# Attention for a pair of heads: two key blocks turned in every second step, three places for turned probabilities, new orders of work

**Trace summary.** How to read it: one execution, slowest core, us unless ns; L and a number is a source line. 1 busy time by engine, 2 the same in 40 slices (tenths; PEclk the granted TensorE clock), 3 DMA queues, 4 the chain that set the end, 5 groups by cost and what they waited for, 6 DMA issues and landing times.

```text
span 1785.5 us, 31643 instructions
## 1 busy us (share of the span) xinstructions
PE 1660.2 (93%) x9536; PEld 1360.2 (76%) x9536; DVE 1432.1 (80%) x2315; ACT 1269.7 (71%) x2376; POOL 787.0 (44%) x715
## 2 busy tenths in 40 slices
PE   6899999999999999999997897789899799799998
PEld 4788888888888888888896787556457555467887
DVE  6688888888887878887886666888888788788996
ACT  4677767776777677777774554899995899694442
POOL 3544444444454444545442111059693089592000
PEclk9999999999999999999998999989999999899999
DMA  2000000000000000000000000023220122131000
GB/s 96 19 25 25 23 29 12 23 23 29 9 22 25 27 15 15 26 23 15 15 6 28 21 0 1 4 95 106 75 93 10 49 84 95 59 128 37 4 22 24
DMA packets 25088, 64.12 MB, mean 36 GB/s; under 512 B 2816, under 2 KB 8960, under 8 KB 24768
## 3 DMA queue, kind: packets, MB, share of 16 engines
q1 hardware_dynamic: 25024, 63.31, 10.8%
HBM read 60.94 MB, written 2.36 MB: 35 GB/s over the span
## 4 chain that ended last, share of the span: by engine, by line
PE 55%; POOL 16%; DVE 13%; issue 10%; ACT 4%; DMA 1%; POOLq 0%; DVEq 0%; ACTq 0%; SPq 0%
POOL m_h L2281 15%; PE ps L547 9%; PE ps L474 9%; PE ps L509 8%; PE ps L532 6%; PE ps L560 5%; PE ps L743 4%; PE ps L659 3%; PE ps L487 3%; PE ps L755 2%; PE ps L680 2%; PE ps L919 1%; PE ps L808 1%; DVE prob L1487 1%; DVE v_lo L1500 1%
## 5 line engine op out<-in xcount | busy, mean ns | idle before, releaser
L2281 POOL TENSOR_TENSOR m_h<-m_h,m_C 128x1024 f32<-128x1024 f32 x128 | 305.8, 2392 | 198.3 <-DVE m_h L2054 198.3
L2179 POOL TENSOR_SCALAR prob<-prob,rinv 128x128 f32<-128x128 f32 (+7 forms) x256 | 243.0, 952 | 226.8 <-DVE rinv L1528 217.5
L2054 DVE TENSOR_TENSOR_SCAN m_h<-m_y,ps 128x1024 f32<-128x1024 f32 x128 | 291.5, 2284 | 56.3 <-PE ps L874 46.3
L2172 POOL TENSOR_SCALAR prob<-prob 128x896 f32<-128x896 f32 (+7 forms) x256 | 203.1, 793 | 259.9 <-ACT prob L1005 230.7
L1494 DVE TENSOR_TENSOR pt_lo<-ps,pt_hi 128x512 fp32r<-128x512 f32 (+2 forms) x320 | 193.9, 606 | 117.6 <-ACT pt_hi L1018 115.6
L881 PE MATMUL ps<-m_h,ident 128*128 128x512 f32 x512 | 250.7, 613 | 9.8 <-POOL m_h L2281 9.8
L1011 ACT ACTIVATE prob<-prob,nmax 128x128 f32<-128x128 f32 (+7 forms) x256 | 197.3, 773 | 74.6 <-DVE nmax L1487 74.1
L1018 ACT ACTIVATE pt_hi<-ps 128x512 fp32r<-128x512 f32 (+2 forms) x320 | 169.6, 530 | 69.8 <-PE ps L532 67.8
L1356 ACT ACTIVATE m_u<-m_uT,m_bT 128x256 f32<-128x256 f32 x512 | 210.6, 494 | 11.7 <-PE ps L874 11.6
L1487 DVE CUSTOM_DVE_ANT_0 prob<-prob,bias 128x640 f32<-128x640 f32 (+7 forms) x256 | 210.3, 834 | 9.6 <-issue 7.1
L532 PE MATMUL ps<-ident,prob 128*128 128x128 f32 x1152 | 190.4, 274 | 5.5 <-POOL prob L2179 5.5
(11 more groups left out here) (244 smaller groups left out, 4036.6 us busy)
## 6 DMA issues: line engine op xcount, KB each, us to landing
m_C<-bc_dram SPq DMA_DIRECT2D x64, 512.0 KB, 3.6
wqk_raw<-wqk_in SPq DMA_DIRECT2D x16, 512.0 KB, 3.2
wv_raw<-wv_in SPq DMA_DIRECT2D x16, 256.0 KB, 2.6
wo_raw<-wo_in SPq DMA_DIRECT2D x16, 256.0 KB, 2.7
x<-x_in SPq DMA_DIRECT2D x2, 1024.0 KB, 6.8
q_raw<-wgu_in SPq DMA_DIRECT2D x8, 256.0 KB, 2.7
raw<-wgu_in SPq DMA_DIRECT2D x1, 2048.0 KB, 8.2
out<-x SPq DMA_DIRECT2D x8, 256.0 KB, 2.1
```

Of the source, the lines that this page charges most:

```text
L2054: nc.vector.tensor_tensor_scan(m_h[:, 2 * (v % 2) + e, :], m_da[:, 2 * (v % 2) + e, :], drive(e), 0.0, ALU.mult, ALU.add).then_inc(scan_do ...
L2172: nc.gpsimd.tensor_scalar(prob[:, at:at + n], prob[:, at:at + n], CLIP, -CLIP, ALU.min, ALU.max).then_inc(s_clipped, 1)
L2179: nc.gpsimd.tensor_scalar(prob[:, at:at + n], prob[:, at:at + n], rinv[:, k:k + 1], 1.0, ALU.mult, ALU.mult).then_inc(norm_done, 1)
L2281: nc.gpsimd.tensor_tensor(state, state, m_C[:, v, :], ALU.mult).then_inc(hc_done, 1)
```

**Starting point.**

| what | value |
|---|---|
| median of 3 runs | 1790.44 us |
| the profiled execution, its time and its span | 1787.45 us, 1785.5 us |
| one attention body (same matmul group at 360.52 and 419.24 us) | 58.72 us |
| TensorE busy, 700 to 760 us (60 us) | 58.85 us |
| VectorE busy in the same stretch | 48.67 us |
| ScalarE busy in the same stretch | 43.33 us |
| GpSimd busy in the same stretch | 29.65 us |
| granted TensorE clock there | 1.00 |

**Reference program.**

```python
s = einsum('bqhd,bkhd->bhqk', q, k) / sqrt(DH)
s = clip(s, -1024, 1024) + alibi_and_causal_mask
attn = softmax(s)
z = einsum('bhqk,bkhd->bqhd', attn, v)
out = einsum('bqo...', z, Wo)          # x = x + out
```

**Modification.**

- At even steps TensorE turns the blocks of this step and of the next one, at odd steps none. The two PSUM banks for them stay two.
- The SBUF tiles for turned probabilities (`pt_hi`, `pt_lo`) get three places in place of two, and the waits that count products are moved by as much.
- The order of the 24 uses and the lists of ScalarE, VectorE and GpSimd are permuted; nothing is added to them or left out. (The steps ahead of the loop follow the new orders in the same way.)

```diff
+        PLACES = 3
...
         prob = place(mem, "prob", [P, (LOW_BLOCKS + 2 * HIGH_BLOCKS) * P])
-        pt_hi = place(mem, "pt_hi", [P, 2, BANK], F32R)
-        pt_lo = place(mem, "pt_lo", [P, 2, BANK], F32R)
+        pt_hi = place(mem, "pt_hi", [P, PLACES, BANK], F32R)
+        pt_lo = place(mem, "pt_lo", [P, PLACES, BANK], F32R)
         edge_hi = place(mem, "edge_hi", [P, 2 * P], F32R)
...
-        LOAD_ROWS = (6, 4, 5, 0, 1, 2, 3, 7, 12, 13, 8, 9, 10, 11, 14, 15)
-        MASK_ROWS = (4, 5, 0, 1, 2, 3, 6, 7, 12, 13, 8, 9, 10, 11, 14, 15)
+        LOAD_ROWS = (4, 6, 5, 1, 0, 2, 3, 7, 12, 13, 10, 8, 11, 9, 14, 15)
+        MASK_ROWS = (4, 0, 1, 2, 5, 3, 6, 7, 12, 13, 8, 10, 11, 9, 14, 15)
         EXP_ROWS = (0, 1, 2, 3, 4, 5, 6, 7, 12, 13, 8, 9, 10, 11, 14, 15)
-        USES = ("s12", "v1", "s13", "out1", "s8", "s9", "s10", "s11", "qk0", "s14", "qk1", "s15",
-                "qk2", "s6", "s4", "qk3", "s5", "s0", "s1", "s2", "s3", "v0", "s7", "out0")
+        USES = ("s12", "v1", "out1", "s13", "s10", "s8", "s11", "s9", "qk0", "s14", "qk1", "s15",
+                "s4", "qk2", "s6", "qk3", "s5", "s1", "s0", "s2", "s3", "v0", "s7", "out0")
         HALF = len(USES) // 2
...
-            return edge[:, P:2 * P] if r0 == 3 else tiles[:, idx % 2, r0 * P:BANK]
+            return edge[:, P:2 * P] if r0 == 3 else tiles[:, idx % PLACES, r0 * P:BANK]
...
                     pe.wait_ge(pt_read, p * 24 + (idx + 1 + 2))
-                cols = (edge_hi, edge_lo)[a][:, :] if r0 == 3 else (pt_hi, pt_lo)[a][:, idx % 2, c0:BANK]
+                cols = (edge_hi, edge_lo)[a][:, :] if r0 == 3 else (pt_hi, pt_lo)[a][:, idx % PLACES, c0:BANK]
                 mm = nc.tensor.matmul(ps[:, 6 + g, c0:BANK], (v_hi, v_lo)[w][:, j, u * DH:(u + 1) * DH], cols,
...
                 for pos, name in enumerate(USES):
-                    pe_transposes(pe, p, pos)
+                    if pos % 2 == 0:
+                        pe_transposes(pe, p, pos)
+                        pe_transposes(pe, p, pos + 1)
                     if has(name, begin, last):
...
                 act.wait_ge(v_full, p * 2 + (m + 1))
-                act.wait_ge(pv_done, p * 24 + (2 if m else 2 - 4))
+                act.wait_ge(pv_done, p * 24 + (PLACES if m else PLACES - 4))
                 nc.scalar.activation(v_hi[:, 4 * m:4 * m + 4, :].rearrange("p t n -> p (t n)"),
...
             def z(p, u, g):
-                act.wait_ge(pv_done, p * 24 + (HALF * u + (12 if g else 4) + 2))
+                act.wait_ge(pv_done, p * 24 + (HALF * u + (12 if g else 4) + PLACES))
                 nc.scalar.activation(z_hi[:, u, g * BANK:(g + 1) * BANK], ps[:, 6 + g, :],
...
                 pts(p, 0)
-                exps(p, 7)
+                pts(p, 1)
                 own_copy(12)
-                pts(p, 1)
                 if not begin:
                     z(p - 1, 1, 1)
-                q_magnitudes(p, b)
+                exps(p, 7)
                 v(p, 1, USES.index("v1"))
                 pts(p, 2)
-                own_copy(13)
                 pts(p, 3)
                 exps(p, 12)
-                exps(p, 13)
+                split_out(p)
+                own_copy(13)
                 pts(p, 4)
+                pts(p, 5)
+                own_copy(10)
+                q_magnitudes(p, b)
                 own_copy(8)
-                pts(p, 5)
-                z(p, 0, 0)
-                own_copy(9)
                 pts(p, 6)
-                own_copy(10)
                 pts(p, 7)
                 own_copy(11)
+                own_copy(9)
                 pts(p, 8)
+                z(p, 0, 0)
+                pts(p, 9)
+                exps(p, 13)
                 if not last:
                     split_v(p + 1)
+                next_qk(0)
                 exps(p, 8)
                 exps(p, 9)
-                next_qk(0)
-                pts(p, 9)
                 exps(p, 10)
+                pts(p, 10)
+                pts(p, 11)
                 exps(p, 11)
                 own_copy(14)
-                pts(p, 10)
                 next_qk(1)
-                pts(p, 11)
-                exps(p, 14)
                 own_copy(15)
                 pts(p, 12)
-                split_out(p)
+                next_copy(4)
+                pts(p, 13)
+                exps(p, 14)
                 next_qk(2)
-                pts(p, 13)
                 exps(p, 15)
+                pts(p, 14)
                 next_copy(6)
-                pts(p, 14)
                 z(p, 0, 1)
-                next_copy(4)
                 pts(p, 15)
...
                 pts(p, 16)
+                pts(p, 17)
                 next_copy(5)
-                pts(p, 17)
-                z(p, 1, 0)
-                next_copy(0)
                 pts(p, 18)
                 next_copy(1)
+                next_copy(0)
                 pts(p, 19)
...
                 pts(p, 20)
+                next_exps(0)
+                if two_on:
+                    split_qk(p + 2)
+                z(p, 1, 0)
+                pts(p, 21)
+                next_exps(1)
                 next_copy(3)
-                pts(p, 21)
-                next_exps(0)
-                next_exps(1)
                 next_exps(2)
-                next_exps(3)
                 if not last:
                     v(p + 1, 0, USES.index("v0"))
+                next_exps(3)
                 pts(p, 22)
+                next_copy(7)
                 next_exps(4)
-                next_copy(7)
                 pts(p, 23)
...
                 next_exps(6)
-                if two_on:
-                    split_qk(p + 2)
...
                 pt_rest(p, 0)
+                q_start(p, b)
                 recip(p, 5)
+                if not begin:
+                    z_rest(p - 1, 1, 1)
                 pt_rest(p, 1)
...
                 recip(p, 7)
-                q_start(p, b)
-                if not begin:
-                    z_rest(p - 1, 1, 1)
+                mask(p, 12)
+                pt_rest(p, 2)
+                v_rest(p, 1, USES.index("v1"))
                 if one_on:
                     qk_weights_rest(p + 1)
-                v_rest(p, 1, USES.index("v1"))
-                pt_rest(p, 2)
-                mask(p, 12)
                 pt_rest(p, 3)
-                q_sums()
-                mask(p, 13)
                 if not begin:
...
                 pt_rest(p, 4)
+                pt_rest(p, 5)
                 recip(p, 12)
-                q_scales()
-                pt_rest(p, 5)
-                recip(p, 13)
+                mask(p, 13)
                 pt_rest(p, 6)
-                z_rest(p, 0, 0)
                 mask(p, 8)
                 pt_rest(p, 7)
-                mask(p, 9)
-                pt_rest(p, 8)
                 mask(p, 10)
                 mask(p, 11)
+                q_sums()
+                pt_rest(p, 8)
+                if not last:
+                    head_bias(p + 1, nb, 0)
+                q_scales()
+                pt_rest(p, 9)
+                mask(p, 9)
+                next_qk(0)
+                out_weights_rest(p)
+                recip(p, 13)
+                pt_rest(p, 10)
+                pt_rest(p, 11)
+                recip(p, 8)
+                z_rest(p, 0, 0)
+                recip(p, 9)
+                recip(p, 10)
                 if not last:
                     v_weights_rest(p + 1)
-                recip(p, 8)
-                next_qk(0)
-                pt_rest(p, 9)
-                recip(p, 9)
-                recip(p, 10)
-                pt_rest(p, 10)
                 recip(p, 11)
+                next_qk(1)
+                pt_rest(p, 12)
+                mask(p, 14)
+                mask(p, 15)
+                recip(p, 14)
+                pt_rest(p, 13)
+                next_qk(2)
+                recip(p, 15)
+                pt_rest(p, 14)
+                z_rest(p, 0, 1)
                 q_signs()
-                mask(p, 14)
-                next_qk(1)
-                pt_rest(p, 11)
-                pt_rest(p, 12)
-                recip(p, 14)
-                out_weights_rest(p)
-                mask(p, 15)
-                next_qk(2)
-                pt_rest(p, 13)
-                pt_rest(p, 14)
-                if not last:
-                    head_bias(p + 1, nb, 0)
-                z_rest(p, 0, 1)
-                recip(p, 15)
                 pt_rest(p, 15)
-                q_values()
                 next_qk(3)
                 pt_rest(p, 16)
-                q_result()
                 pt_rest(p, 17)
...
                 pt_rest(p, 18)
+                pt_rest(p, 19)
+                next_mask(0)
+                q_values()
+                next_mask(1)
+                next_mask(2)
+                next_mask(5)
+                next_recip(0)
+                pt_rest(p, 20)
+                pt_rest(p, 21)
                 z_rest(p, 1, 0)
-                pt_rest(p, 19)
-                next_mask(5)
-                pt_rest(p, 20)
-                next_mask(0)
```

(43 more changed lines are left out.)

**After the run.** Change in run time: -1.2%.

| | before | after |
|---|---|---|
| median of the timed runs | 1790.29 us | 1768.26 us (1765.88 to 1768.81, 4 runs) |
| ratio, with its 95% interval | | 0.9875 (0.9858 to 0.9892) |
| the profiled execution, its time and its span | 1787.45 us, 1785.5 us | 1768.31 us, 1766.7 us |
| one attention body, first sequence | 58.72 us | 56.93 us |
| one attention body, second sequence | 57.87 us | 56.97 us |

The time fell by 22.0 us. In the traces the 15 bodies from the first out0 to the last went from 863.94 to 843.65 us, 20.3 us less, and that out0 began 0.9 us sooner, although the first turn came 2.6 us later (48.86 against 46.22 us). Of these 21.2 us what follows the last out0 gave 2.4 back in this pair of executions (the spans differ by 18.8 us, the times by 19.1; the other 2.9 us between the medians do not show in this pair).

What follows compares the result with a forecast made beforehand. TensorE was taken to bound the attention part, busy 58.85 of 60 us. From 1790 us, less 15 for the out1 stop, less 4 for short waits, plus 1 back: 1772 us, 8 times in 10 between 1757 and 1794 us.

Steps and rivals of the forecast that it cites:

- Turning two blocks together saves TensorE nothing by itself: TensorE's turns in attention: 0.11 us a turn, with no fixed cost of a switch that fewer groups would save.
- The long stop before out1: TensorE's wait at out1, 1.08 us in 15 bodies: some 1.0 of 1.1 us each would go, 15 us.
- The cause of that stop is wqk_lo: VectorE's list: v_lo, which frees the banks out1 needs, is written only after wqk_lo, 1.43 us long.
- The stop is priced by itself: Out1's stop in 15 bodies: counted as 15 us won, then simply added to the other terms.
- The turns in twos cost 1 us: Doubled turns ask for an earlier block's lo part a use sooner, while three places free ScalarE: 1 us back.
- the wait for the banks: Second turn of each couple waits for VectorE's reading: 0.2 us at 12 couples, 16 bodies, 38 us; 1809 us; slower 0.20.
- the short stops of the first sequence: Short waits of TensorE on qk_lo in attention: 4 us more would go.

Runs made afterwards that it cites:

- the mended kernel with single turns: Kernel after, but with one turn in each step, two places and four list entries moved (block 11's included): 1783.10 us, ratio 0.9959.

**Why the prediction was right, and where it was wrong.**

The main cause of the 22.0 us is that TensorE, which bounds the attention part, hardly stands still any more: its stops were 2.08 us in a body of 58.72 us and are 0.34 us in one of 56.93 us, while the rest of the body, 56.6 us, is unchanged (bodies of the first sequence). Neither half of the change does that alone. With the turns in twos and three places but the old orders the kernel took 1814.87 us, with the new orders but single turns 1884.37 us, with both 1768.26 us, against 1790.29 us before.

- **Turning two blocks together saves TensorE nothing by itself.** Right: one turn took 0.11 us of its time and so did each of four and each of eight in a row.
- **The long stop before out1 (the output projection of the pair before) goes.** Right, and it is the largest single term. Its size was too small: 1.08 us was read from the idle time in the bracket of a row, but the distance between matmul starts shows 1.34 us in the first sequence, 1.28 in the second and 0.65 in the last body, 18.8 us in 15 bodies in place of 15. With only out1 put back as the fourth use (and ScalarE's copy of s13 put ahead of wo_hi with it), the new kernel took 1777.38 us and 0.69 us of the stop came back, so some 9 of the 22.0 us hang on out1's third place; the other half of the stop the new lists remove.
- **The cause of that stop is wqk_lo (the lo part of the q/k weights) ahead of v_lo on VectorE.** Wrong. With only these two swapped the kernel before took 1794.13 us, and the stop shrank from 1.34 to 1.16 us: v_hi, which ScalarE writes behind a cast and q_abs, was itself ready only 0.22 us before v_lo started, and after the swap VectorE stood idle for 1.09 us until it was. The last releaser that a trace names had a second one just behind it.
- **The stop is priced by itself, as if the other waits stayed as they are.** That came out for the whole change, in which all lists were rewritten, and not for its parts. With out1 third in the old orders the kernel took 1836.13 us, as the exp of row 13 then held ScalarE's list up and TensorE stopped for 2.42 us; with that exp moved it took 1792.15 us, with 2.10 us of stops, 0.46 of them at out1. With the old lists a stop taken away in one place came back in another.
- **The turns in twos cost 1 us, through VectorE's reading of the banks.** Too small, and another wait. The new stop is 0.34 us in a body, about 5 us in all, and it waits for a scaled row of probabilities, not for a bank; that the turns in twos cause it is not shown, as the mended kernel with single turns has one of 0.76 us at the same block. But the wait for the banks, named as the way to end slower, is real: with the old orders it was 1.80 us in one body, about 29 us in 16, and the kernel lost 25 us against the runs of before beside it. With the new lists that wait shows only once from 60 to 940 us, for 2.1 us in the last body.
- **What the prediction did not see** is what the turns in twos are for. They bring the second block of a pair to ScalarE and VectorE one use sooner. The new lists put it ahead of copies that free TensorE's banks; with single turns ScalarE stands before that block (2.71 us before block 9) and TensorE stops for 2.28, 2.12 and, once these two were mended, 3.30 us. With four entries of the lists moved the new orders with single turns took 1783.10 us in place of 1884.37, so most of the loss was the queues standing before a block not yet turned, and the lower clock behind such stops. The 15 us that remain between this and 1768.26 us are open: whether other lists, the turns in twos or the third place win them was not tried apart.

The sum, 1772 us, came within 4 us of the measured 1768.26 us partly by luck, as terms that were each too small stand on both sides of it. In the 14 bodies from the first out0 to the last but one the traces show 18.8 us won (816.07 to 797.27 us). The stops there give 18.1 us for out1, 5.2 us for the short stops of the first sequence (0.74 us in 7 bodies; 4 were forecast) and 4.7 us back for the new ones (1 was forecast), 18.6 us in all. The last body gave another 1.5 us that these terms do not explain, and the rest of the 22.0 us between the medians lies outside what the two traces show of the bodies.

The busy share told less of this. In one body of the first sequence TensorE was busy for 57.45 of 58.72 us before and for 56.75 of 56.93 us after; 1.27 us not busy is less than the 1.79 us that were won there. The Trainium skill says the same in "Perfetto Trace Analysis", Identifying the Most-Contended Engine: matmul busy time is a poor measure of the room left, because matmuls are pipelined. Here the trace agrees for the first sequence, where the distance between starts showed 2.08 us of stops; in the second, with 1.04 us not busy in a body, 1.28 us of stop and 0.90 us won, the two differ little.

**What to carry to other kernels.**

With in-order queues on every engine, an order of work is one object across all engines: price a stop from the distance between starts, then look who else was late just behind the releaser that the trace names, and expect that curing one list alone moves the stop. Doing work earlier on the bounding engine (here a turn one use ahead) can be worth time at no saving of its own, if it lets the other queues go on without standing before it (here at most the 15 us that the mended single turns left open); but the lists of those queues must be rewritten with it: here each half without the other lost.

**What the runs showed of the hardware.**

A long stop can cost more than its own length, through the granted clock. In the run of the new orders with single turns and three entries moved, four stretches about the stop of 3.30 us (stretch and its length, then busy us and count of TensorE, weight loads, VectorE, ScalarE and GpSimd; then granted clock, DMA share, GB/s):

```profile
386.70:390.00 3.30, 0.16 (x3) 0.03 (x1) 1.63 (x3) 1.26 (x2) 3.04 (x5) 0.89 0.49 142
390.00:393.50 3.50, 3.50 (x15) 3.50 (x16) 1.75 (x4) 1.30 (x2) 0.98 (x1) 0.50 0.04 16
393.50:399.00 5.50, 5.50 (x23) 4.46 (x22) 1.89 (x5) 2.71 (x5) 1.74 (x2) 0.77 0.00 0
399.00:405.00 6.00, 6.00 (x35) 5.29 (x34) 4.49 (x8) 4.20 (x8) 2.06 (x2) 1.00 0.09 16
```

TensorE stood, and then worked for 3.5 us at 0.50, which is 1.2 GHz, and came back to 2.4 GHz in the course of the next stretch. The Trainium skill ("TensorE: Matmul & The Clock Gate", Part 1) has these two levels for an idle and a busy array; the trace agrees. In the run with out1 third in the old orders the same view shows a stop of 2.42 us that was not followed by a lower clock, and, one body later, the same stop (2.41 us) followed by one, in the third row:

```profile
370.40:373.00 2.60, 0.34 (x4) 0.16 (x2) 1.02 (x3) 1.78 (x5) 0.00 (x0) 1.00 0.00 0
373.00:378.00 5.00, 5.00 (x29) 4.14 (x30) 4.15 (x14) 3.41 (x8) 3.46 (x6) 1.00 0.00 0
433.60:437.50 3.90, 3.85 (x13) 3.28 (x14) 2.67 (x9) 2.30 (x5) 1.49 (x3) 0.56 0.00 0
```

In the first sequence of that run the bodies take 60.7 and 62.2 us in turn. So stops of two to three microseconds sometimes cost the slower stretch as well, and the stop of 1.34 us at out1 before the change did not (granted clock 1.00 in the 9 us from 351 to 360 us, after the one that begins at 349.10 us).
